# Window attention: the second variance product, its log and the root moved to the front of step 2

### Which function is being tuned?

```python
def _ln_c(v, eps=1e-06):
    m = jnp.mean(v, axis=1, keepdims=True)
    s = jnp.var(v, axis=1, keepdims=True)
    return (v - m) / jnp.sqrt(s + eps)
...
x = jnp.roll(x, (-SHIFT, -SHIFT), axis=(2, 3))          # 4, 4
qkv = jnp.einsum('bchw,oc->bohw', x, qkv_w)              # then windows of 8 x 8, 4 heads of 16
...
attn = jnp.einsum('wnqd,wnkd->wnqk', q, k) * SCALE
attn = attn + bias[None]
attn = attn.reshape(B, nW, NH, N, N) + mask[None, :, None]
attn = jax.nn.softmax(attn, axis=-1).reshape(B * nW, NH, N, N)
...
x = x + _L0_conv_ref(_ln_c(x), L0_conv_qkv_w, L0_conv_proj_w, L0_conv_proj_b, L0_conv_bias_table)
```

### What does the change do?

On TensorE the product `variance(n + 1, 1)` goes from behind the value products of step 2 to straight behind its scores, ahead of the QKV products for step 3. On ScalarE the second log and the root go from behind the copies of Q, K and values to the front of step 2. Nothing else is altered: the instructions are the same, with the same waits.

```diff
             def strip(bp, i, n, k, first, last):          # ScalarE
                 def body(s, j, after, back1, back2):
+                    if j == 2 and not last:
+                        log(n + 1, 1)
+                        root(n + 1)
                     if j == 3 and not first:
                         save_turned(n - 1, (k - 1) % 2, 0)
                     if after:
                         save_qk(*after[0:2])
                     if back2:
                         save_values(back2[0])
-                    if j == 2 and not last:
-                        log(n + 1, 1)
-                        root(n + 1)
                     if j == 1 and not last:
                         square(n + 1, 1)
                     exponential(s, j)
...
             def strip(bp, i, n, k, first, last):          # TensorE
                 def body(s, j, after, back1, back2):
                     scores(s)
+                    if j == 2 and not last:
+                        variance(n + 1, 1)
                     if after:
                         qkv(after[0], after[1], after[3], after[2])
...
                     if back2:
                         values(*back2[0:2])
-                    if j == 2 and not last:
-                        variance(n + 1, 1)
                     if back1:
                         turn_probs(*back1[0:2])
```

### What does the profiler show before the change?

How to read it: one execution, slowest core, us unless ns; L and a number is a source line. 1 busy time by engine, 2 the same in 40 slices (tenths; PEclk the granted TensorE clock), 3 DMA queues, 4 the chain that set the end, 5 groups by cost and what they waited for, 6 DMA issues and landing times. The chain is left out here.

```text
span 6366.9 us, 134286 instructions
## 1 busy us (share of the span) xinstructions
PE 5093.5 (80%) x47166; PEld 3298.5 (52%) x47166; DVE 4332.0 (68%) x9746; ACT 3663.5 (58%) x6942; POOL 1155.6 (18%) x1068
## 2 busy tenths in 40 slices
PE   7887887538968885799969997308999999948887
PEld 4564664224533332699969995104555555513332
DVE  7896887884358987622223447697777777758886
ACT  5775776565547774522243225366776767647664
POOL 2332332062200002400000000131111112221110
PEclk9998998758979997699989999659999999979999
DMA  1111112333358885200000124337666666547777
GB/s 33 38 32 32 38 38 78 72 100 85 106 159 278 274 275 165 74 0 0 0 0 0 66 99 129 71 94 99 81 81 81 81 81 81 68 136 244 235 234 224
DMA packets 794232, 646.13 MB, mean 101 GB/s; under 512 B 496551, under 2 KB 644199, under 8 KB 793779
## 3 DMA queue, kind: packets, MB, share of 16 engines
q1 hardware_dynamic: 792755, 639.06, 40.4%
q0 software_dynamic: 1024, 1.05, 0.1%
HBM read 549.78 MB, written 90.20 MB: 101 GB/s over the span
## 5 line engine op out<-in xcount | busy, mean ns | idle before, releaser
L2367 PE MATMUL sw_pC<-sw_row,sw_wc 128*128 128x128 f32 x10160 | 1159.6, 275 | 56.1 <-DVE sw_row L2242 54.9
L2367 PEld LDWEIGHTS sw_pC<-sw_row,sw_wc 128*128 128x128 f32 x10160 | 1148.3, 191 | 58.2 <-DVE sw_row L2242 55.5
L2801 PE MATMUL sp_pC<-sp_work,sp_bands 64*64 64x512 f32 (+11 forms) x14592 | 986.6, 428 | 43.7 <-issue 43.7
L2230 DVE SCALAR_TENSOR_TENSOR sw_row<-sw_pC,sw_y 128x128 f32<-128x128 f32 x1016 | 337.1, 332 | 793.1 <-PE sw_pC L2367 793.1
L2801 PEld LDWEIGHTS sp_pC<-sp_work,sp_bands 64*64 64x64 f32 x14592 | 601.9, 133 | 431.7 <-issue 365.3
L2740 ACT ACTIVATE sp_pC<-sp_pC,sp_par 128x512 f32<-128x512 f32 x832 | 597.8, 740 | 372.3 <-PE sp_pC L2801 349.0
L1781 DVE TENSOR_TENSOR t_z<-t_z,t_ht 128x1024 f32<-128x1024 f32 x512 | 626.2, 1271 | 83.3 <-DMA t_z<-gate_rows 44.1
L1944 PE MATMUL t_pO<-t_z,t_ew 128*64 128x512 f32 x2048 | 529.3, 636 | 114.7 <-DVE t_z L1781 111.1
L2299 ACT ACTIVATE sw_y<-sw_row 128x128 f32 (+1 forms) x762 | 265.2, 348 | 593.4 <-DVE sw_row L2230 593.4
L2697 DVE TENSOR_TENSOR sp_work<-sp_work,sp_pC 128x512 f32<-128x512 f32 x512 | 351.0, 687 | 170.8 <-ACT sp_pC L2740 170.3
L307 POOL TENSOR_TENSOR wa_sc<-wa_sc,wa_sm 128x1024 f32<-128x1024 f32 x128 | 243.5, 1903 | 677.7 <-DVE wa_sm L396 677.7
(11 more groups left out here) (380 smaller groups left out, 9825.8 us busy)
## 6 DMA issues: line engine op xcount, KB each, us to landing
t_z<-gate_rows SPq DMA_DIRECT2D x512, 512.0 KB, 7.4
sp_bands<-windows SPq DMA_DIRECT2D x128, 512.0 KB
c_spent<-tokens SPq DMA_DIRECT2D x128, 256.0 KB, 2.6
cb_xs<-tokens SPq DMA_DIRECT2D x128, 256.0 KB, 2.9
wa_xs<-in_x SPq DMA_DIRECT2D x64, 256.0 KB, 3.0
tokens<-wa_xt SPq DMA_DIRECT2D x128, 128.0 KB, 1.9
tokens<-cb_h SPq DMA_DIRECT2D x64, 256.0 KB, 3.0
t_xs<-tokens SPq DMA_DIRECT2D x32, 512.0 KB, 10.2
```

Of the source, the lines that this page charges most:

```text
L2230: dve.scalar_tensor_tensor(row[par][c][:, :, PAD:PAD + P2], pC[c][:, 0:2 * P2].rearrange("p (b w) -> p b w", b=2), 0.0, line(sweep, c, i), ...
L2367: ins = pe.matmul(pC[c][:, 0:2 * P2], wc[:, sweep, m, :], row[1 - par][c][:, :, m:m + P2], start=(m == 0), stop=(m == 4))
L2801: ins = pe.matmul(out[halves[to], :, low * lo:low * hi], band[halves[k], (NV * g + j) % BANDS, q, AT[k][tap], :], v[halves[k], :, low * at ...
```

### How long did it take before?

| | before |
|---|---|
| time, median of 3 (range) | 6373.99 us (6368.72 to 6379.43) |
| profiled execution, its own time | 6368.72 us |
| its span | 6366.9 us |
| busy: PE, DVE, ACT, POOL | 80%, 68%, 58%, 18% |
| mean granted TensorE clock | 0.909 |
| subtraction of the softmax maximum (DVE, line 389) | x128, 206.5 us busy, 1613 ns of one |
| probabilities times reciprocal (POOL, line 307) | x128, 243.5 us busy, 1903 ns of one, 677.7 us idle before, released by DVE line 396 |

### What was predicted before the run?

VectorE was taken to bound the window-attention stage. To 6374 us the prediction added 29 us (30 x 0.98) for the delayed exponential and 4 us for later TensorE products: 6407 us, range 6386 to 6428 us.

### Faster or slower?

The kernel now needs 0.84% more time.

| | before | after |
|---|---|---|
| median (range) | 6372.22 us (6368.72 to 6379.43) | 6426.45 us (6420.86 to 6432.86) |
| ratio after / before | | 1.0084, 95% interval 1.0067 to 1.0099 |
| span of the profiled execution | 6366.9 us | 6418.5 us |
| mean granted TensorE clock | 0.909 | 0.902 |
| waits of VectorE for V (its line 370), attention stage | 8.3 us | 43.8 us |

Both medians are over four executions. The kernel is 54 us slower. The attention stage holds the loss: the first event of the next stage on GpSimd comes at 1105.7 us in place of 1055.6 us, 50.1 us later, of 51.6 us of span. From the strip's root to the next strip's root an undisturbed strip took 29.60 us before. After the change most take 31.1 to 31.6 us, and a few take exactly 30.46 us.

What follows compares the result with a forecast made beforehand.

Steps and rivals of the forecast that it cites:

- VectorE sets the pace: Window-attention stage: VectorE busy 29.20 of 32 us at granted clock 1.00, so a change counts only where VectorE waits longer.
- The second log and the root do not come earlier: Step 2: the moved variance product still waits for the first log, ending about 475.92 us; log and root end at 478.98 us.
- The copies delay the exponential: Step 2, ScalarE: copies after the root push the exponential 1.38 us; VectorE's row sum loses 0.98 us, 30 times, 29 us.
- Projection, turn-out and scores on TensorE arrive late: TensorE, after the moved QKV products: these later products arrive with little slack, for which 4 us were added.
- The QKV products take their own 2.2 us behind the variance product and end just in time: Step 2, TensorE: QKV products take 2.2 us, ending near 478.1 us, just when VectorE wants V; no loss charged.
- The GpSimd addition does not part from VectorE's subtraction: Subtraction at 475.34 us: parting it from the addition would return 51 us, giving about 6356 us; called unlikely, faster 0.04.

### Why was the prediction right in direction and range, and short in size?

The forecast was 6407 us, +33 us; measured was 6426.45 us, +54 us, just inside the range of 6386 to 6428 us. The main cause of the measured loss is two costs, neither of which gives anything back: the Q, K and value copies now stand between the root and the softmax exponential on ScalarE (about +29 us with all that follows, measured with the hole filled), and an idle hole of 2.85 us on TensorE lets its clock fall to half in 22 of 30 strips, so that V, wanted by VectorE, comes late (about +25 us by the medians, 17.5 us by one trace of each kernel). With the hole filled by work of no use the kernel took 6402.5 us.

**VectorE sets the pace: right.** It was busy 29.20 of 32 us before. Every cost showed as a new wait of VectorE.

**The second log and the root do not come earlier: right.** The forecast was that the variance product still waits for the first log. It started 0.83 us after the start of that log, and 0.84 us before the change (1012.95 after 1012.12 us; 474.79 after 473.95 us), and the second log and the root followed at the same distances. Moving an instruction forward gains nothing where its input is what it waits for. The Trainium skill's page "PSUM — Partial Sum Buffer", section "Engine vs sequencer instructions", says that ScalarE's and VectorE's queues are strict first-in, first-out and that matmuls start and complete in program order. The traces agree: all that stood behind the waiting product waited with it, 2.85 us.

**The copies delay the exponential, 0.98 us a strip, 29 us in all: right, a little high.** The exponential starts 2.20 us after the root where the clock held (379.11 against 376.91 us), against 0.97 us before (478.89 against 477.92 us), so the delay is 1.23 us and not the 1.38 us of the forecast. VectorE's slack hides a part, and an ordinary strip grew by 0.86 us, from 29.60 to 30.46 us; 30 times that is 26 us. Leaving out the two K copies of that step gave back 0.73 us a strip, to 29.73 us, and the kernel then took 6385.59 us. That the total with the hole filled, 28.7 us, is so near the 29 us is partly chance, as it holds more than this term.

**Projection, turn-out and scores on TensorE arrive late and cost 4 us more: near in size, by luck.** With the hole filled, VectorE shows no new wait for these products in ordinary strips. The four strips in which the loop turns over grew by 8.9 us together (129.0 to 138.0 us), 5.5 us more than four times 0.86 us. Before the first scores of such a turn TensorE stands about 3.1 us in its instruction issue, and 2.9 to 3.4 us with the hole filled; in one turn VectorE waited 1.83 us for these scores before and 2.85 us with the hole filled. TensorE's clock has a part in it: behind this stop it fell in three of the four turns before and in all four with the hole filled. How much of the growth is that, and how much is TensorE's lost slack, was not isolated. This is the row of such a turn before; the same 32 scores took 1.10 us elsewhere:

```profile
707.41 1.98 PE L571 MATMUL wa_pS<-wa_ks,wa_qs 32*64 32x128 f32 x32 [3.12 <-issue]
```

**The QKV products take their own 2.2 us behind the variance product and end just in time, so their delay costs nothing: this step failed.** It took durations from a TensorE that had no hole, and applied them behind the hole that moving the variance product opens. After the 2.85 us the granted clock was 0.50, the 1.2 GHz level, and the products took 3.6 us in the strip read (1.65 and 1.98 us), so that V was ready 1.15 us late; in strips where the clock fell earlier, 2.3 us. Of the 8 strips where the clock held, V was in time in 7, as forecast; the eighth, the first of an image pair, waited 0.91 us for it, as it did with the hole filled. In the others this term, put at nothing, came to about 25 us in all by the medians (6426.45 against 6402.5 us for the same order with the hole filled) and to 17.5 us by the traces. The Trainium skill's page "TensorE: Matmul & The Clock Gate", section "What's actually happening", says that TensorE has two clock rates, 1.2 GHz when idle and 2.4 GHz when busy, and that activity releases the throttle. The trace agrees: the granted clock was 0.50 or 1.00 in the stretches read, and added matmuls kept it at 1.00 around step 2.

**The GpSimd addition does not part from VectorE's subtraction: right.** The subtraction beside it took 2.87 us after and 2.88 us before.

A second pair of runs shows the same two costs with the hole elsewhere. With ScalarE's half of the change alone (log and root first, TensorE's order as before) the kernel took 6458.87 us: TensorE stood 3.55 us before the projection, and projection, turn-out and the next scores ran slowly. With that hole filled it took 6400.65 us. With TensorE's half alone, log and root left behind the copies, it took 6521.62 us, and VectorE waited 3.85 us for the root. Which of TensorE's two orders is used hardly matters at the full clock (6402.5 against 6400.65 us); what matters is how long TensorE stands still and what comes behind.

### What carries over to other kernels?

When a change makes an engine wait ahead of work that filled that wait, charge the work behind it twice: once for its new start, and once for its duration at the clock that the idle time leaves; on TensorE look at the granted clock of the stretch and not of the whole page, which moved only from 0.909 to 0.902. An instruction that waits for its input gains nothing from an earlier place in the queue, and all that it passes pays for it. Work of no use in an unavoidable hole can be worth its place: 2 us of extra matmuls a strip took 24 us off the changed kernel, though the order before was still better.

### What did the runs show of the hardware?

- The same hole did not always have the same effect. Of 30 holes of 2.84 to 2.99 us, all with a variance product, Q, K and V behind them, 22 were followed by a stretch at a granted clock of 0.50 and 8 were not. Where in the products the fall began differed too: at the variance product (2.05 us in place of 1.10) or only in the QKV products. What sets the 8 apart stays open. The largest idle times of TensorE in an ordinary strip of the kernel before, 1.4 us ahead of a mean product and 1.3 us ahead of the turn-out, left the clock at 1.00. Longer ones did not always: behind the 3.1 us of a loop turn it fell in three of four cases of the kernel before, and at the start of each image pair it fell behind 2.2 us ahead of the Q and K products (the V products at 62.51 us took 1.98 us in place of 1.09).
- The fall is short but well placed: the value products right behind QKV were back at 0.72 us, close to their 0.65 us, in the strip read. A few microseconds of slow clock in 22 of 30 strips came to 17.5 us by the traces and about 25 us by the medians, since they lay where VectorE had no slack.
